# Cross-attention and mixture-of-experts layer on one core: attention spread over nine units, front queues reordered, empty products ahead of the first work

## What was changed

The empty products multiply a zeroed tile into a bank that is not read: 19 at the start, one after the keys. On TensorE the up products of unit 0, the routing logits and the queries move ahead of unit 1, and the values to unit 2; on ScalarE an exponential of one element stands where no silu has run yet, the values are copied by ScalarE without their bias (it is added to the transposed context), and unit weights are split in another order; on VectorE the first four tiles are normalised before the statistics of the attention's tiles, and the routing maximum comes ahead of the keys. The low half of unit 0's weights and the addition of the bias to tile 7 go from VectorE to GpSimd. The rope tables of keys and queries become one. Scores, softmax steps and contexts go to other steps and banks, the exponentials from unit 7 to unit 8, and the transposes of the second group behind the ups of unit 13.

```diff
-scores_ps = [*att, bank[4]]
+scores_ps = [*att, down_ps[0], *att, bank[4], att[0]]
-ctx_ps = [att[1], bank[4], att[1]]
+ctx_ps = [bank[4], att[1], att[2]]
...
 (GpSimd, front)
-            pool.wait_ge(ld_values, 16)
+            pool.wait_ge(xn_ready, 4)
+            weights_low(0)
+            pool.wait_ge(ld_keys, 16)
             then(nc.gpsimd.tensor_copy(gw_hl[:, 0:E], aw["gw"]))
...
+                if m == 3:
+                    pool.wait_ge(ld_x7, 16)
+                    add_ob(7, 8)
...
 (ScalarE)
+            def values():
+                act.wait_ge(v_ps, 1)
+                act.wait_ge(pair_blank, 1)
+                nc.scalar.copy(v2[:], value_ps[0:R2, NB * D:2 * NB * D].rearrange("k (b d) -> k b d", b=NB))
+                for e in range(2):
+                    rows_ = slice(KEY2 * e, KEY2 * e + KEY2)
+                    pairs = value_ps[rows_, 0:NB * D].rearrange("k (n e d) -> k n e d", e=2, d=DH)
+                    last = nc.scalar.copy(vpair[rows_, :, :, e, 0:DH].rearrange("k b j d -> k (b j) d"), pairs[:, :, e, :])
+                last.then_inc(v_ready, 1)
...
             deviation(3, 7, 1)
             weights_high(0)
+            xT_high(0)
             deviation(NT, NT + 3, 2)
-            xT_high(0)
+            act.wait_ge(sd_ready, 2)
+            nc.scalar.activation(sd[:, NT + 3:NT + 4], sd[:, NT:NT + 1], ACT.Exp)
             weights_high(1)
+            weights_high(2)
+            route_exp(0)
             act.wait_ge(xn1T_ps, 1)
             nc.scalar.copy(xn1T[:], down_ps[0][:, 0:NQ]).then_inc(xn1T_ready, 1)
-            weights_high(2)
-            route_exp(0)
+            weights_high(3)
...
+                if m == 5:
+                    values()
...
 (VectorE)
+            nc.vector.memset(idle[:], 0.0).then_inc(idle_zeroed, 1)
...
             last.then_inc(var_ready, 1)
+            normalise([3, 4, 5, 6], 3)
             dve.wait_ge(ld_xa, 16)
             norm_stats([0, 1, 2], NT)
-            normalise([3, 4, 5, 6], 3)
-            dve.wait_ge(w_hi_ready, 1)
-            nc.vector.tensor_tensor(w_lo[:, 0, :], w[:, 0, :], w_hi[:, 0, :].bitcast(F32),
-                                    ALU.subtract).then_inc(w0_lo_ready, 1)
+            xT_low(0)
             normalise([0, 1, 2], NT).then_inc(xn1_ready, 1)
-            xT_low(0)
+            route_shift(0)
             keys()
-            route_sub(0)
+            route_rank(0)
             route(0)
...
                 if m == 0:
-                    values()
                     queries()
-                    dve.wait_ge(ld_x7, 16)
-                    then(add_ob(7, 8))
-                    norm_stats([7], 7)
...
 (TensorE)
+            def keep_warm(n):
+
+                for _ in range(n):
+                    nc.tensor.matmul(att[2][:, :], idle[:, 0:P], idle[:], start=True, stop=True)
+
+            pe.wait_ge(idle_zeroed, 1)
+            keep_warm(N_WARM)
             pe.wait_ge(ld_c1, 16)
             turn_x(0)
             pe.wait_ge(ld_keys, 16)
...
+            keep_warm(N_FILL)
             pe.wait_ge(w_hi_ready, 1)
             pe.wait_ge(xT_hi_ready, 1)
             nc.tensor.matmul(gate_ps[:, :], w_hi[:, 0, 0:P], xT_hi[:, 0, :], start=True, stop=False)
+            nc.tensor.matmul(up_ps[0][:, :], w_hi[:, 0, P:2 * P], xT_hi[:, 0, :], start=True, stop=False)
+            pe.wait_ge(pool_gw, 1)
+            logits(0)
             pe.wait_ge(xn1_ready, 1)
...
+            nc.tensor.matmul(down_ps[0][:, 0:NQ], aw["qw"], xn1T[:], start=True, stop=True)
+            nc.tensor.matmul(att[0][:, 0:NQ], aw["qws"], xn1T[:], start=True, stop=True).then_inc(q_ps, 1)
             for m in range(2 * NCH):
...
                 if m == NCH - 1:
+                    turn_x(1)
+                    down(NCH - 4)
                     turn_xr()
                     logits(1)
...
-SPLIT_AT = {0: [3, 4], 1: [5], 2: [6, 7], 3: [8], 5: [9], 7: [10], 8: [11], 9: [12], 10: [13]}
+HIGH_SPLIT_AT = {1: [4], 3: [5], 4: [6], 5: [7], 6: [8], 7: [9], 8: [10], 9: [11], 10: [12], 11: [13]}
+LOW_SPLIT_AT = {1: [4], 3: [5, 6], 4: [7], 6: [8], 7: [9], 8: [10], 9: [11], 10: [12], 11: [13]}
-EXP_UNIT = 7
+EXP_UNIT = 8
+HIGH_AT = LOW_AT | {EXP_UNIT - 1: [EXP_UNIT - 3, EXP_UNIT - 2], EXP_UNIT: []}
+HIDDEN_AT = {EXP_UNIT: [], EXP_UNIT + 1: [EXP_UNIT, EXP_UNIT + 1]}
+DOWN_AT = {EXP_UNIT + 1: [], NCH: [], LAST - 1: [], LAST: [LAST - 5, LAST - 4, LAST - 3, LAST - 2]}
-SCORES_AT = [6, 9, 11, 12]
-SOFTMAX_AT = [6, 7, 8, 9, 9, 10, 11, 11, 12]
+SCORES_AT = [8, 11, 13, 15]
+SOFTMAX_AT = [8, 8, 10, 10, 12, 12, 14, 14, 16]
...
-    15: [("turn_probs", 0), ("turn_probs", 1), ("down", EXP_UNIT - 4), ("context", 0), ("turn_probs", 2), ("context", 1)],
+    19: [("turn_probs", 0), ("turn_probs", 1), ("down", EXP_UNIT - 3), ("context", 0), ("turn_probs", 2), ("context", 1)],
...
-    20: [("context", 6), ("turn_ctx", 1)],
-    21: [("project", 1)],
-    22: [("turn_ctx", 2)],
-    23: [("project", 2)],
+    23: [("context", 5), ("context", 6)],
+    24: [("turn_ctx", 1), ("turn_ctx", 2)],
+    25: [("project", 1), ("project", 2)],
```

More of the change, by code:

```diff
@@ L76 @@
 ATT_ROWS = [128, 128, 64]
-NQ = sum(ATT_ROWS)
-QCOL = [0, 128, 256]
+NPOS = 160
+NQ = NB * NPOS
 KEY2 = 128 - WINDOW
@@ L96 @@
 C1, C1_W = columns(ident=P, half=8, eps=1, thr=E * E)
-C2, C2_W = columns(cosk=NB * S_CTX, sink=NB * S_CTX, m16=H, m4=4, m8=H2, valid=1, cosq=NQ, sinq=NQ)
-AW, AW_W = columns(ctxT=NB * S_CTX, kw=D, kws=D, vw=D, ctx2T=NB * R2, ctx1T=NB * P, bias=5, gw=E, qw=D, qws=D, ow=D)
+C2, C2_W = columns(cos=NPOS, sin=NPOS, m16=H, m4=4, m8=H2, valid=1)
+AW, AW_W = columns(ctxT=NB * S_CTX, kw=D, kws=D, bias=6, gw=E, vw=D, ctx2T=NB * R2, ctx1T=NB * P, qw=D, qws=D, ow=D)
+N_WARM, N_FILL = 19, 1
 AW_PARTS = [0, AW["vw"][0], AW["qw"][0], AW_W]
@@ L117, in build @@
         ob = sb("ob", [P, D])
-        vb = sb("vb", [P, D])
         w = sb("w", [P, NCH, CW])
@@ L122, in build @@
         gw_hl = sb("gw_hl", [P, 2 * E], F32R)
+        idle = sb("idle", [P, GT], BF16)
         stats = sb("stats", [P, NT + 3, 6])
@@ L126, in build @@
         rstd = sb("rstd", [P, NT + 3])
-        sd = sb("sd", [P, NT + 3])
+        sd = sb("sd", [P, NT + 4])
         xn = sb("xn", [P, NT + 3, D])
         xn1T = sb("xn1T", [P, NQ])
-        q2 = sb("q2", [P, NQ])
         qT = sb("qT", [P, NQ])
-        k2 = sb("k2", [P, NB * S_CTX])
         kT = sb("kT", [P, NB * S_CTX])
@@ L186, in build @@
         ld_keys, ld_values, ld_queries = sem("ld_keys"), sem("ld_values"), sem("ld_queries")
-        ld_ob, ld_vb, ld_xT = sem("ld_ob"), sem("ld_vb"), sem("ld_xT")
+        ld_ob, ld_xT = sem("ld_ob"), sem("ld_xT")
         comb_stored = sem("comb_stored")
@@ L191, in build @@
         ld_w = [sem(f"ld_w{i}") for i in range(len(W_LOADS))]
-        stored = sem("stored")
+        stored, idle_zeroed = sem("stored"), sem("idle_zeroed")
         dve_raw, pool_raw = sem("dve_raw"), sem("pool_raw")
@@ L196, in build @@
         pool_gw, w_hi_ready = sem("pool_gw"), sem("w_hi_ready")
-        w0_lo_ready, w_lo_ready = sem("w0_lo_ready"), sem("w_lo_ready")
+        w_lo_ready = sem("w_lo_ready")
         xn1_ready, xn1T_ps, xn1T_ready = sem("xn1_ready"), sem("xn1T_ps"), sem("xn1T_ready")
@@ L225, in gate_bank @@
         def gate_bank(m):
+            if m == 1:
+                return att[1]
             if m == EXP_UNIT:
-                return value_ps
+                return att[1]
             return att[0] if m > NCH and (m - NCH) % 2 else gate_ps
@@ L269, in _ @@
                 sp.dma_start(w[:, a:b, :], wall[:, a:b, :]).then_inc(ld_w[i], 16)
-                if i == 1:
-                    sp.dma_start(vb[:], rows[1:2, :].partition_broadcast(P)).then_inc(ld_vb, 16)
                 if i == 2:
@@ L371, in _ @@
             block_keys()
+            weights_low(3)
             for m in range(2 * NCH):
-                for n in SPLIT_AT.get(m, []):
+                for n in LOW_SPLIT_AT.get(m, []):
                     weights_low(n)
@@ L376, in _ @@
                     block_last_keys()
-                if m == 6:
+                if m == 3:
+                    pool.wait_ge(ld_x7, 16)
+                    add_ob(7, 8)
+                if m == 8:
                     block_last_values()
-                if m == 8:
                     pool.wait_ge(xn1_ready, 1)
                     add_ob(0, 3)
-                if m == 1:
+                if m == EXP_UNIT + 1:
                     make_rstd(7, 8)
@@ L446, in ctxT_copy @@
                 act.wait_ge(cT_ps, t + 1)
-                nc.scalar.copy(cT[:, t, 0:r], ctx_ps[t][:, TC:TC + r]).then_inc(cT_ready, 1)
+                nc.scalar.activation(cT[:, t, 0:r], ctx_ps[t][:, TC:TC + r], ACT.Identity, bias=aw["bias"][:, 5:6]).then_inc(cT_ready, 1)
             def deviation(a, b, n):
@@ L479, in _ @@
                     xT_high(1)
-                for c in SPLIT_AT.get(m, []):
+                for c in HIGH_SPLIT_AT.get(m, []):
                     weights_high(c)
```

(110 more changed lines are left out.)

25 lines of the change are left out of this document (9 added, 16 removed).

## The computation

```python
def attention(query, key, value):            # 16 heads of 8, window of 64 keys back, 77 keys
    q = rope(query @ q_w.T + q_b) * d ** -0.5
    k = rope(key @ k_w.T + k_b); v = value @ v_w.T + v_b
    scores = q . k in the window, masked; probs = softmax(scores)
    return (probs @ v) @ o_w.T + o_b

def ffn(x):                                  # 8 experts of 176, top 2, and a shared one of 352
    scores = softmax(x @ gate_w.T); combine = top-2 weights * 2.5
    g = silu(x @ w_gate) * (x @ w_up); y = sum_e combine[:, e] * (g_e @ w_down_e)
    return y + (silu(x @ sw_gate) * (x @ sw_up)) @ sw_down

x = x + attention(layernorm(x), ctx, ctx)    # x: 2 x 512 x 128, ctx: 2 x 77 x 128
x = x + ffn(layernorm(x))
```

## Baseline

| | before |
|---|---|
| median of 3 runs | 99.77 us |
| the profiled execution's own time | 99.95 us |
| its span | 98.1 us |
| TensorE products busy | 83.3 us (85%) |
| VectorE busy | 79.1 us (81%) |
| GpSimd busy | 58.1 us (59%) |
| ScalarE busy | 54.5 us (56%) |
| TensorE share of the chain that ended last | 64% |
| ScalarE share of it | 14% |

### One profiled run, no edit

How to read it: one execution, slowest core, us unless ns; L and a number is a source line. 1 busy time by engine, 2 the same in 40 slices (tenths; PEclk the granted TensorE clock), 3 DMA queues, 4 the chain that set the end, 5 groups by cost and what they waited for, 6 DMA issues and landing times.

```text
span 98.1 us, 1427 instructions
## 1 busy us (share of the span) xinstructions
PE 83.3 (85%) x421; PEld 63.2 (64%) x421; DVE 79.1 (81%) x174; ACT 54.5 (56%) x105; POOL 58.1 (59%) x55
## 2 busy tenths in 40 slices
PE   0001999998589999989999999999999999999970
PEld 0001787754355577968877688877878787787860
DVE  1077958998999999396799899997785889998980
ACT  0604479896406399944625448698524557546700
POOL 0030555887970949393999985700027999499500
PEclk9999999999999999999999999999999999999999
DMA  2699896105991000000000000000499700000003
GB/s 48 198 366 406 325 414 259 40 7 168 423 330 51 0 0 3 0 0 0 0 7 0 0 3 0 0 0 7 66 362 374 251 25 0 0 0 0 0 0 107
DMA packets 4199, 10.40 MB, mean 106 GB/s; under 512 B 592, under 2 KB 2128, under 8 KB 3936
## 3 DMA queue, kind: packets, MB, share of 16 engines
q1 hardware_dynamic: 3328, 9.21, 26.6%
q10 hardware_dynamic: 864, 1.11, 3.3%
HBM read 9.76 MB, written 0.56 MB: 105 GB/s over the span
## 4 chain that ended last, share of the span: by engine, by line
PE 64%; ACT 14%; DVE 7%; DMA 6%; issue 4%; ACTq 1%; DVEq 0%
PE bank L852 12%; PE bank L813 11%; PE bank L814 10%; PE bank L815 10%; DMA xr<-x_tiles 6%; PE bank L859 6%; ACT L435 3%; ACT sg L435 2%; PE bank L957 2%; ACT near L426 2%; ACT w_hi L402 2%; PE bank L788 2%; ACT hid_hi L442 2%; DVE hid_lo L674 2%; PE bank L910 1%
## 5 line engine op out<-in xcount | busy, mean ns | idle before, releaser
L355 POOL TENSOR_TENSOR hid<-raw,spread 128x512 f32<-128x512 f32 x22 | 34.4, 1579 | 16.9 <-DMA spread<-comb_rows 10.0
L435 ACT ACTIVATE sg<-bank 128x512 f32<-128x512 f32 (+1 forms) x28 | 16.7, 598 | 24.3 <-PE bank L815 24.1
L674 DVE TENSOR_TENSOR hid_lo<-hid,hid_hi 128x512 fp32r<-128x512 f32 (+1 forms) x27 | 24.7, 919 | 1.7 <-ACT hid_hi L442 1.7
L813 PE MATMUL bank<-xT_hi,w_hi 128*128 128x512 f32 (+1 forms) x55 | 22.9, 416 | 0.6 <-DVE hid L667 0.4
L814 PE MATMUL bank<-xT_lo,w_hi 128*128 128x512 f32 (+1 forms) x55 | 21.8, 396 | 0.0
L815 PE MATMUL bank<-xT_hi,w_lo 128*128 128x512 f32 (+1 forms) x55 | 21.7, 395 | 0.0
L323 POOL TENSOR_TENSOR w_lo<-w,w_hi 128x384 fp32r<-128x384 f32 x13 | 14.2, 1101 | 7.0 <-ACT w_hi L402 7.0
L667 DVE TENSOR_TENSOR raw<-sg,bank 128x512 f32<-128x512 f32 x22 | 15.0, 681 | 4.1 <-ACT sg L435 2.6
L442 ACT CAST hid_hi<-hid 128x512 fp32r<-128x512 f32 (+1 forms) x27 | 16.5, 616 | 0.5 <-DVE hid L667 0.5
L813 PEld LDWEIGHTS bank<-xT_hi,w_hi 128*128 128x128 f32 (+1 forms) x55 | 10.3, 187 | 4.4 <-issue 1.5
L815 PEld LDWEIGHTS bank<-xT_hi,w_lo 128*128 128x128 f32 (+1 forms) x55 | 10.2, 186 | 2.6
(11 more groups left out here) (137 smaller groups left out, 124.1 us busy)
## 6 DMA issues: line engine op xcount, KB each, us to landing
spread<-comb_rows SPq DMA_DIRECT2D x2, 1024.0 KB, 8.7
w<-wall SPq DMA_DIRECT2D x2, 768.0 KB, 11.6
spread<-comb_rows SPq DMA_DIRECT2D x2, 768.0 KB, 5.2
spread<-comb_rows SPq DMA_DIRECT2D x4, 256.0 KB, 3.7
w<-wall SPq DMA_DIRECT2D x1, 576.0 KB, 10.3
c_sb<-c SPq DMA_DIRECT2D x1, 488.5 KB, 7.4
w<-wall SPq DMA_DIRECT2D x1, 384.0 KB, 8.5
outT<-xrT SPq DMA_DIRECT2D x3, 128.0 KB, 6.3
```

The costliest lines, as they stand in the source:

```text
L355: nc.gpsimd.tensor_tensor(hid[:, m % 4, :], raw[:, m % RAW, :], spread[:, min(c - NSH, E), :], ALU.mult).then_inc(scaled, 1)
L435: nc.scalar.activation(sg[0:wc, m % 3, :], gate_bank(m)[0:wc, :], ACT.Silu).then_inc(silu_done, 1)
L674: nc.vector.tensor_tensor(hid_lo[0:wc, m % 4, :], hid[0:wc, m % 4, :], hid_hi[0:wc, m % 4, :].bitcast(F32), ALU.subtract).then_inc(lo_done, 1)
L813: nc.tensor.matmul(dst, wh, xT_hi[:, g, :], start=True, stop=False)
```

## On the chip

Run time went up by 10.8%.

The changed kernel takes 110.53 us (median of 4 runs, 110.24 to 112.01) against 99.63 us before (4 runs). The ratio is 1.1083 with a 95% interval of 1.1035 to 1.1131, so it is 11% slower, and far outside the range.

A forecast was written before the change was run, and what follows sets the result against it. TensorE was taken as almost gapless from about 28 us, so gains lay in the front chain of transposes, table loads and VectorE; 2.3 + 1.4 + 0.3 - 0.6 = 3.4 us gave 96.4 us, between 94.9 and 98.6 us.

The forecast's parts named there:

- The wait of 1.5 us for VectorE's score reads should go, 1.4 us.: TensorE's wait for VectorE's score reads: VectorE loses an addition and the values, scores spread wider; 1.4 of 1.5 us saved.
- The second group's transposes stand right before their use, one copy that is not covered, 0.6 us.: Second group's transposes, now right before their use: one uncovered ScalarE copy, priced as a loss of 0.6 us.
- The front gains 2.3 us.: Chain to the first silu at 16.6 us: three terms, together 3.3 us, less 1.0 us given back, leave 2.3 us.
- The table load: ScalarE in the front: the exponential's table load, 1.28 us, moves into waiting time; silu's own 1.28 us load stays.
- the normalisation: VectorE in the front: three statistics and their aggregation put behind normalising the first four tiles, up to 0.9 us gained.
- the first products: TensorE after its idle start: empty products bring the later pace to slow first products, gaining 0.7 and 0.4 us.
- the term for the four transposes: TensorE in the front: four transposes take 1.15 us, later 0.44; the later pace would gain 0.7 us.
- Contexts in three banks save 0.3 us.: TensorE's context products: spreading them over three banks saves perhaps 0.3 us of short gaps.
- The other side: Units 8 to 14: late second-group norms make TensorE wait some 4.5 us, giving 100.9 us; slower had chance 0.08.

## Looking back

### Why the prediction was wrong

**The main cause.** The change made TensorE stand idle in three places: 4.1 us at the first down product, 2.1 us at a context product (probabilities times values) in unit 10 and 2.15 us at the second group's logits. Behind the first and the last of them it then worked at half clock (granted clock 0.50) in the profiled execution. With three edits of order alone, and everything else of the change kept, the kernel took 98.64 us instead of 110.53 us: the downs of units 0 to 2 behind the up of unit 6; the low half of the second group's x ahead of a hidden tile's on VectorE; and the last values and a bias addition on GpSimd one unit earlier. The profiled spans are 110.2 and 96.2 us, and the gap of 14.0 us can be read off the gates in the two traces; the gate of unit 10 in the changed kernel and then with the three edits:

```profile
49.14 0.50 PE L821 MATMUL bank<-xT_hi,w_hi 128*128 128x512 f32 x1 [0.63 <-POOL w_lo L322]
```

```profile
42.35 0.50 PE L822 MATMUL bank<-xT_hi,w_hi 128*128 128x512 f32 x1 [0.63 <-POOL w_lo L322]
```

Up to this gate the gap is 6.8 us, 0.5 us of it from a later start of the work on x and 6.3 us from the wait at the first down and the half clock behind it. To the gate of unit 13 another 2.3 us come from the low half beside GpSimd; to the gate of unit 14, 2.7 us from the second logits; and behind it about 2.2 us from the half clock that follows. The prediction took TensorE as almost gapless from about 28 us on and the products there as left alone by the change; all of this loss but the 0.5 us lies behind 24 us. Which waits are followed by half clock, and for how long, differs between executions, and what decides it stays open.

**"The wait of 1.5 us for VectorE's score reads should go, 1.4 us."** This step failed, and it is the largest miss. In place of that wait came one of 4.1 us. The prediction counted VectorE's work, which does become less, and not the new condition: one score tile was put into the bank of the down products, so the first down has to wait for four reads where it had waited for the rotated queries alone. The reads end at 28.1 us, about as late as the down of unit 0 started before (28.4 us), so the lead of 1.6 us from the front ended there. That down in the kernel before:

```profile
28.41 0.50 PE L852 MATMUL bank<-hid_hi,w_hi 128*128 128x512 f32 x1
```

With the downs placed later alone, no wait for score reads was over 0.2 us, and the kernel took 105.3 and 109.7 us.

**"The second group's transposes stand right before their use, one copy that is not covered, 0.6 us."** The place was right, the size was not: 2.15 us of waiting and about 3 us of half clock behind it. What ended the wait was not ScalarE's copy (done at 68.1 us) but VectorE's subtraction at 70.1 us, behind another low half. With the subtraction taken first the wait was 0.3 us and the time 106.4 and 109.1 us.

**"The front gains 2.3 us."** Right in direction and in most of the mechanism. The first silu came 1.24 us earlier and the gate of unit 3 1.6 us. In this execution VectorE began its work on x 0.4 us later than before (5.69 against 5.26 us), which is not the change's doing: in the profile with all three edits it began at 5.18 us. Counted from that start, the first silu came 1.7 us earlier. The table load did move into waiting time (10.7 us), the normalisation began 1.1 us earlier by the same count, and the first products did reach the later pace: a key product takes 0.26 us, where it took 0.51 us. But the term for the four transposes failed: to the next product they take 0.84 us, where they took 0.94 us, since VectorE delivers a tile only every 0.26 us. Without the empty products the changed kernel took 111.48 us, and its first silu came 1.1 us later by the same count, so they are worth about 1 us, and they are not what lowers the clock.

**"Contexts in three banks save 0.3 us."** Not to be seen: where the contexts run, a VectorE low half took 3.81 us, normally 0.68, beside a row of GpSimd instructions, and the contexts waited 2.1 us for the copy behind it. The Trainium skill's page "SBUF — State Buffer", section "Who interferes with whom", says that a VectorE instruction with two inputs in SBUF contends with GpSimd's reads, by an exclusive lock for a whole instruction. The traces agree on who is held: the low half, with two such inputs, and not the copy of a bank, 0.69 us beside the same row. They also show more than one instruction's worth: the low half lasted through three whole GpSimd instructions and ended 0.6 us into a fourth, a small one. With the GpSimd work one unit earlier the low half took 1.40 us, and with the low half behind the copies this wait was gone too.

**The other side.** The sentence for it expected waits of 4.5 us at units 8 to 14, and 100.9 us. Waits of about that sum were there, 2.1 us in unit 10 and 2.15 us behind unit 13, but what ended them was a low half beside GpSimd and VectorE's order, not late norms. The 4.1 us at unit 4 and the half clock, about 5.4 us in the profiled execution (2.2 and 3.2 us), were in no term. The page of the kernel before shows a full clock in every slice, so nothing in it gave a price for idle time beyond the idle time.

**What was right.** With the three edits the change is worth about 1.2 us (98.64 against 99.80 us), a third of the 3.4 us forecast, and the ranges of the two (97.65 to 99.35 and 98.86 to 100.08 us) overlap. In its profiled execution the gate of unit 3 starts 2.1 us earlier than in the kernel before (18.77 against 20.86 us) and the span is 1.9 us shorter (96.2 against 98.1 us), so in these two traces the front accounts for the gain. Behind it the waits for score reads fell from 1.5 to 0.2 us, as forecast, but two waits for GpSimd's low halves of weights, 1.0 us together, are new.

### What to carry to other kernels

When a change gives a bank a second use, write down what the next user of the bank now waits for, and find in the trace when that ends; less work on the engine that releases it is no answer, for its order decides. In an engine's queue, put the operation that another engine waits for ahead of one that is needed two units later. A hollow of a few microseconds on TensorE can be followed by slow products that cost as much again (here 2.2 us behind 4.1 us and 3.2 us behind 2.15 us), and work moved to GpSimd can hold back VectorE where both read tiles, so look at both engines' rows side by side.

### What the runs showed of the hardware

- TensorE's granted clock fell from 1.00 to 0.50 behind the idle stretch of 4.1 us in all three profiles that have it, and behind those of about 2.1 us in four of six. It fell, too, behind waits of 0.6 and 0.8 us among the attention's small products, in three profiles. It rose again 3 to 14 us later while TensorE was busy without a pause. The two levels are 2.4 and 1.2 GHz; 512 columns start every 0.23 and 0.43 us. The Trainium skill's page "TensorE: Matmul & The Clock Gate", section "What's actually happening", names the same two levels, with the lower one as the state of an idle engine. The stretches with one level throughout agree on the levels (0.50 or 1.00); that the clock also falls behind waits of 0.6 us is what the traces show beyond it.
- The fall is not the same in every execution. One kernel took 100.0 to 102.3 us five times and 106.2 to 106.9 us four times, and the profile of one of the latter has 13 us of half clock behind a wait of 2.1 us. Without the empty products a wait of 2.2 us was followed by no fall.
- The first products after the start ran at half pace in the kernel before (a key product 0.51 us) and in the changed kernel without empty products (0.51 us), but not behind the empty products (0.26 us). The page of the profile gives a granted clock of 1.00 there in all three, so the row of the clock says nothing ahead of its first fall.
